# The start of a first attention: its input fetched in three parts, and its value groups divided around the first scores

### Which function is being tuned?

```python
x = x + _L0_xattn_ref(_layernorm(x, axis=-1), ctx_1024, ctx_1024, L0_xattn_Wq, L0_xattn_bq, ...)
...
q = _split_heads(query @ Wq + bq)        # 16 heads of 16, query is the normalised x
k = _split_heads(key_in @ Wk + bk)       # 77 keys of ctx_1024 in each batch
v = _split_heads(value @ Wv + bv)
scores = jnp.einsum('bhqd,bhkd->bhqk', q, k) / jnp.sqrt(jnp.float32(HD))
weights = jax.nn.softmax(scores, axis=-1)
ctx = jnp.einsum('bhqk,bhkd->bhqd', weights, v)
ctx = ctx.transpose(0, 2, 1, 3).reshape(query.shape[0], -1, D)
return ctx @ Wo + bo
```

### Which lines change?

x is fetched in three parts: tile 0 of each batch at once, without waiting for the key weights, then tiles 1 to 3, then tiles 4 to 7. VectorE makes tile 0's statistics before the keys, and tile 0's normalisation between the keys and kbd. TensorE transposes tile 0 and makes its queries between the value groups; the first scores wait for three groups instead of five. Groups 3 and 4 go to banks 4 and 5, and are made in the body for n = 0, ahead of the second scores. The statistics of tiles 1 to 3 and the bias of groups 3 and 4 are done by VectorE at the end of the body for n = -1, the statistics of tiles 4 to 7 at the end of the body for n = 0. The wait for the third group's masking moves from before the pipeline to just before the second subtraction at n = -1.

```diff
--- before.py
+++ after.py
@@ -316,7 +316,9 @@
         OT = ps[:, 6, D:2 * D].rearrange("p (c q) -> p c q", c=2)
         OUT = ps[:, 7, 0:D]
 
-        x_in = [sem(f"x_in{g}") for g in range(2)]
+        x_in = [sem(f"x_in{g}") for g in range(3)]
+        XPARTS = (slice(0, 1), slice(1, TPB // 2), slice(TPB // 2, TPB))
+        UBANK = (0, 1, 2, 4, 5)
         k_in = sem("k_in")
         v_in = sem("v_in")
         q_in = sem("q_in")
@@ -477,10 +479,12 @@
                 for j in parts:
                     nc.gpsimd.tensor_tensor(rstd[:, :, j], rstd[:, :, j], power[:, :, j], ALU.pow).then_inc(done, 1)
 
-            deviations(sA["aggr"], 1, sA["rstd"], 0, (slice(0, 1), slice(1, TPB // 2)))
+            deviations(sA["aggr"], 1, sA["rstd"], 0, XPARTS[0:1])
 
             pool.wait_ge(v_in, 48)
             for g in range(5):
+                if g == 3:
+                    deviations(sA["aggr"], 2, sA["rstd"], 2, XPARTS[1:2])
                 pool.wait_ge(sA["kv_sb"], g + 2)
                 for q in range(4):
                     b, c, j = v_unit(4 * g + q)
@@ -488,7 +492,7 @@
                     last = nc.gpsimd.tensor_tensor(vbd[0:r, b, c, j, :, 0:HD], VTMP[g][0:r, q].rearrange("p (h d) -> p h d", h=HC),
                                                    bcast(vmask[0:r, j], 2, HD), ALU.mult)
                 last.then_inc(sA["vbd_ready"], 1)
-            deviations(sA["aggr"], 2, sA["rstd"], 3, (slice(TPB // 2, TPB),))
+            deviations(sA["aggr"], 3, sA["rstd"], 4, XPARTS[2:3])
             pool.wait_ge(q_in, 64)
 
             def deviation_of(m):
@@ -623,11 +627,11 @@
 
         @block.scalar
         def _(act):
-            for g in range(2):
+            for g, js in enumerate(XPARTS):
+                if g == 1:
+                    act.wait_ge(k_in, 48)
                 for b in range(B):
-                    if g == 0 and b == 0:
-                        act.wait_ge(k_in, 48)
-                    act.dma_start(x[:, b, 4 * g:4 * g + 4, :], io["x"][b, 512 * g:512 * g + 512, :].rearrange("(j p) d -> p j d", p=P)).then_inc(x_in[g], 16)
+                    act.dma_start(x[:, b, js, :], io["x"][b, P * js.start:P * js.stop, :].rearrange("(j p) d -> p j d", p=P)).then_inc(x_in[g], 16)
             act.wait_ge(v_in, 48)
             for b in range(B):
                 for c in range(2):
@@ -916,14 +920,14 @@
 
             def input_stats(g):
                 dve.wait_ge(x_in[g], 32)
-                for j in range(4 * g, 4 * g + 4):
+                for j in range(XPARTS[g].start, XPARTS[g].stop):
                     for b in range(B):
                         last = nc.vector.bn_stats(st_all[:, b, j], x[:, b, j, :])
                 last.then_inc(sA["stats"], 1)
 
             def input_means(g):
                 dve.wait_ge(sA["stats"], g + 1)
-                for j in range(4 * g, 4 * g + 4):
+                for j in range(XPARTS[g].start, XPARTS[g].stop):
                     for b in range(B):
                         last = nc.vector.bn_aggr(mv[:, b, j], st_all[:, b, j])
                 last.then_inc(sA["aggr"], 1)
@@ -932,32 +936,30 @@
                 dve.wait_ge(sA["kv_ps"], g + 2)
                 for q in range(4):
                     b, c, j = v_unit(4 * g + q)
-                    last = nc.vector.tensor_tensor(VTMP[g][0:rows(j), q], ps[0:rows(j), g, P * q:P * q + P], bv[0:rows(j), P * c:P * c + P], ALU.add)
+                    last = nc.vector.tensor_tensor(VTMP[g][0:rows(j), q], ps[0:rows(j), UBANK[g], P * q:P * q + P], bv[0:rows(j), P * c:P * c + P], ALU.add)
                 last.then_inc(sA["kv_sb"], 1)
 
 
+            input_stats(0)
+            input_means(0)
             dve.wait_ge(k_in, 48)
             dve.wait_ge(sA["kv_ps"], 1)
             for c in range(2):
                 last = nc.vector.tensor_scalar(kT[:, c], ps[:, 7, 2 * LK * c:2 * LK * (c + 1)].rearrange("p (b k) -> p b k", b=B),
                                                bk[:, c:c + 1], HD ** -0.5, ALU.add, ALU.mult)
             last.then_inc(sA["kv_sb"], 1)
+            dve.wait_ge(sA["rstd"], 2)
+            normalise(0, 0)
             dve.wait_ge(sA["kv_sb"], 1)
             for c in range(2):
                 for b in range(B):
                     last = nc.vector.tensor_tensor(kbd[:, b, c], bcast(kT[:, c, b], 1, HC), bcast(kmask[:], 2, LK), ALU.mult)
             last.then_inc(sA["kbd_ready"], 1)
-            input_stats(0)
-            input_means(0)
+            normalise(0, 1)
 
             dve.wait_ge(v_in, 48)
-            add_value_bias(0)
-            add_value_bias(1)
-            dve.wait_ge(sA["rstd"], 2)
-            normalise(0, 0)
-            for g in range(2, 5):
+            for g in range(3):
                 add_value_bias(g)
-            dve.wait_ge(sA["vbd_ready"], 3)
 
             def normalise2(n):
                 b, j = tile_at(0, n)
@@ -982,12 +984,11 @@
                     nc.vector.tensor_tensor(pr[:, c].rearrange("p (a h) k -> p a h k", a=4), SA_[:, :, c],
                                             bcast(nmax[:, :, c], 3, LK), ALU.subtract).then_inc(sA["sub_done"], 1)
 
-                if isinstance(i, int) and n == 0:
-                    dve.wait_ge(sA["rstd"], 3)
-                    input_means(1)
-                if isinstance(i, int) and n == 1:
-                    dve.wait_ge(sA["rstd"], 5)
-                if live(i, u + 2):
+                if n == 0:
+                    dve.wait_ge(sA["rstd"], 4)
+                if n == 6:
+                    dve.wait_ge(sA["rstd"], 6)
+                if n >= 0 and live(i, u + 2):
                     normalise(i, u + 2)
                 if live(i, u - 1):
                     wait(dve, sA["o_ps"], n)
@@ -1011,6 +1012,8 @@
                     wait(dve, sA["xo_ready"], n)
                     wait(dve, sA["x1_kept"], n - 1)
                     nc.vector.tensor_tensor(xs[:, b], x[:, b, jj, :].squeeze(1), OUT, ALU.add).then_inc(sA["x1_ready"], 1)
+                if n == -1:
+                    dve.wait_ge(sA["vbd_ready"], 3)
                 if live(i, u + 1):
                     subtract(1)
                 if live(i, u - 1):
@@ -1021,8 +1024,14 @@
                 if n in (NT - 2, NT - 1):
                     for m in range(*BEHIND[n]):
                         normalise2(m)
-                if isinstance(i, int) and n == -1:
+                if n == -1:
                     input_stats(1)
+                    input_means(1)
+                    for g in range(3, 5):
+                        add_value_bias(g)
+                if n == 0:
+                    input_stats(2)
+                    input_means(2)
 
             pipeline(body)
 
@@ -1442,15 +1451,15 @@
             last.then_inc(sA["kv_ps"], 1)
             pe.wait_ge(sA["rep_ready"], 1)
             pe.wait_ge(v_in, 48)
-            for g in range(5):
+
+            def values(g):
                 for q in range(4):
                     b, c, j = v_unit(4 * g + q)
                     for k in range(DK):
-                        last = nc.tensor.matmul(ps[0:rows(j), g, P * q:P * q + P],
+                        last = nc.tensor.matmul(ps[0:rows(j), UBANK[g], P * q:P * q + P],
                                                 ctx_rep[:, k, b].rearrange("p h k -> p (h k)")[:, P * j:P * j + rows(j)],
                                                 wv[:, k, P * c:P * c + P], start=k == 0, stop=k == DK - 1)
                 last.then_inc(sA["kv_ps"], 1)
-            pe.wait_ge(q_in, 64)
 
             def transpose_tile(i, s):
                 m = 2 * i + s
@@ -1486,11 +1495,15 @@
                     last = nc.tensor.matmul(ps[0:E, 2 + p % 2, 0:PAIR * P], gw[:, k, :], xnT2[:, p % 2, k, :], start=k == 0, stop=k == DK - 1)
                 last.then_inc(sB["lg_ps"], 1)
 
+            values(0)
             pe.wait_ge(sA["kv_sb"], 1)
             transpose_tile(0, 0)
+            values(1)
+            pe.wait_ge(q_in, 64)
             queries(0, 0)
+            values(2)
             pe.wait_ge(sA["kbd_ready"], 1)
-            pe.wait_ge(sA["kv_sb"], 6)
+            pe.wait_ge(sA["kv_sb"], 4)
 
             def body(i, u):
                 n = 2 * i + u
@@ -1524,6 +1537,9 @@
                                                     kbd[r, 1 - u, c, 2 * a:2 * a + 2, :].rearrange("p h k -> p (h k)"), start=True, stop=True)
                     last.then_inc(sA["s_ps"], 1)
 
+                if n == 0:
+                    for g in range(3, 5):
+                        values(g)
                 if live(i, u + 1):
                     wait(pe, sA["q_ready"], n + 2)
                     scores()
@@ -1544,6 +1560,8 @@
                     gate(1)
                 if live(i, u + 2):
                     transpose_tile(i, u + 2)
+                if n == 0:
+                    pe.wait_ge(sA["kv_sb"], 6)
                 if live(i, u):
                     transpose_weights(0)
                 if live(i, u - 1):
```

### What did one profiled run look like?

The page is one execution under the profiler, slowest core; times in us unless marked ns, Lnnn a source line. Parts: engine busy times, 40 slices in busy tenths (PEclk is TensorE's granted clock), DMA queues, the critical chain, the costliest instruction groups (busy, mean ns, idle before and its releaser), DMA issues.

```text
span 662.4 us, 12929 instructions
## 1 busy us (share of the span) xinstructions
PE 625.4 (94%) x4480; PEld 569.7 (86%) x4480; DVE 489.1 (74%) x1254; ACT 266.3 (40%) x789; POOL 231.0 (35%) x286
## 2 busy tenths in 40 slices
PE   7589999999979999999889999999999988999996
PEld 7478889867869999999689999999999976888885
DVE  4867777764744789985568978777877865888885
ACT  1246556556335766654113232323233222332322
POOL 0522121223532345430135554454345451221211
PEclk9689999998698999999789999999999987999999
DMA  8990000030021111111300000000000000000000
GB/s 234 348 248 4 1 1 2 1 125 20 0 88 49 49 49 49 41 44 19 125 1 1 1 1 1 1 1 2 1 1 1 1 1 0 18 25 25 17 26 24
DMA packets 24245, 27.30 MB, mean 41 GB/s; under 512 B 4851, under 2 KB 22325, under 8 KB 23925
## 3 DMA queue, kind: packets, MB, share of 16 engines
q1 hardware_dynamic: 20197, 19.26, 9.7%
q0 software_dynamic: 1872, 5.11, 2.9%
q10 hardware_dynamic: 2112, 2.10, 1.0%
HBM read 22.27 MB, written 4.19 MB: 40 GB/s over the span
## 4 chain that ended last, share of the span: by engine, by line
PE 85%; DVE 6%; issue 3%; DMA 3%; POOL 2%; ACT 0%; SPq 0%; POOLq 0%; ACTq 0%; DVEq 0%
PE ps L1871 12%; PE ps L1691 11%; PE ps L1801 10%; PE ps L1779 9%; PE ps L1513 5%; PE ps L1698 5%; PE ps L1788 4%; PE ps L1794 4%; PE ps L1554 2%; PE ps L1471 2%; PE ps L1646 2%; PE ps L1503 2%; PE ps L1769 2%; DMA x<-in_x 1%; PE ps L1679 1%
## 5 line engine op out<-in xcount | busy, mean ns | idle before, releaser
L1801 PE MATMUL ps<-krbd,rot 128*128 128x154 f32 x512 | 78.6, 297 | 0.0
L1691 PE MATMUL ps<-work,b 128*128 128x128 f32 x624 | 73.9, 279 | 0.2 <-issue 0.2
L1691 PEld LDWEIGHTS ps<-work,b 128*128 128x128 f32 x624 | 72.7, 196 | 0.5 <-ACT work L771 0.4
L1801 PEld LDWEIGHTS ps<-krbd,rot 128*128 128x128 f32 x512 | 71.9, 193 | 0.0
L548 POOL DMA_INDIRECT lg_all<-xn_dram,tok_i x39 | 39.5, 1014 | 68.3 <-PE ps L1679 52.7
L582 POOL TENSOR_TENSOR pc<-pc,pmax 128x616 f32<-128x616 f32 x32 | 38.9, 1217 | 59.8 <-DVE pmax L1269 59.8
L771 ACT ACTIVATE work<-ps,bst 128x128 f32<-128x128 f32 x156 | 48.9, 364 | 26.3 <-PE ps L1691 26.3
L578 POOL TENSOR_TENSOR pc<-pc,psm 128x616 f32<-128x616 f32 x32 | 39.8, 1245 | 43.5 <-DVE psm L1277 43.5
L1257 DVE TENSOR_TENSOR rot<-ps,trig 128x512 f32<-128x512 f32 x64 | 43.9, 685 | 6.9 <-PE ps L1788 6.6
L1779 PE MATMUL ps<-vw_hi,pcT_hi 128*128 128x256 f32 (+1 forms) x160 | 48.7, 305 | 0.0
L1779 PE MATMUL ps<-vw_hi,pcT_lo 128*128 128x256 f32 (+1 forms) x160 | 46.3, 290 | 0.0
(11 more groups left out here) (267 smaller groups left out, 1607.2 us busy)
## 6 DMA issues: line engine op xcount, KB each, us to landing
w<-in_L_ffn_w SPq DMA_DIRECT2D x6, 1024.0 KB
x<-in_x ACTq DMA_DIRECT2D x4, 512.0 KB, 9.7
xn_dram<-xng SPq DMA_DIRECT2D x16, 128.0 KB, 1.8
we<-in_L_ffn_We SPq DMA_DIRECT2D x2, 1024.0 KB, 6.6
out<-y SPq DMA_DIRECT2D x16, 128.0 KB, 1.7
trig<-in_c_trig SPq DMA_DIRECT2D x1, 1024.0 KB, 10.0
b<-in_L_xattn_w_out SPq DMA_DIRECT2D x1, 1024.0 KB, 11.0
b<-in_L_ffn_b SPq DMA_DIRECT2D x1, 1024.0 KB, 4.7
```

The costliest lines, as they stand in the source:

```text
L1691: last = nc.tensor.matmul(ps[:, 3 * l + s, P * m:P * m + P], stage[:, s, l, k, P * m:P * m + P], (hx, h1)[l][:, s, k, :], start=k == 0, st ...
L1801: last = nc.tensor.matmul(ps[:, g, 2 * LK * q:2 * LK * (q + 1)], rot[:, g, w, q, :], krbd[:, w, v].rearrange("p a k -> p (a k)"), start=Fa ...
```

### How fast was the old version?

| | |
|---|---|
| time, median of 3 runs | 665.61 us (664.33 to 667.67) |
| the profiled execution's own time, and its span | 664.18 us, 662.4 us |
| busy share of the span | PE 94%, PEld 86%, DVE 74%, ACT 40%, POOL 35% |
| granted TensorE clock over the span | 0.947 of full |
| chain that ended last, by engine | PE 85%, DVE 6%, issue 3%, DMA 3%, POOL 2% |
| x, each of four transfers of 512 KB | 9.7 us from issue to landing, first issue at 5.38 us |
| bo, the last of the four transfers that q_in counts | issued at 6.00 us, landed 7.6 us later |
| period of the attention's pipeline once it runs evenly | 6.78 us a tile (rsum at 41.53, 48.31, 55.10 us) |

### Faster or slower?

Run time went down by 0.8%.

The changed kernel takes 661.86 us (median of 9 executions, 658.55 to 663.98) against 667.67 us (9 executions, 664.33 to 669.27) for the kernel before on the same chip: ratio 0.992, 95% interval 0.9892 to 0.9948. In a second comparison it took 663.49 us against 665.75: ratio 0.9956 (0.9931 to 0.9982). It is faster, by 0.2 to 1.1%.

A forecast was written before the change was run, and what follows sets the result against it. Latency, not TensorE, was taken to bound the kernel where the change acts. First weights 8.3 us earlier, less 1.9 us given back by late statistics, make 6.4 us off 665.61: 659.2 us, range 656.5 to 662.8.

The forecast's parts named there:

- The forecast of the time: Whole kernel: 659.2 us, 656.5 to 662.8, off 665.61; faster by over 0.5% at 0.85, within 0.5% 0.12, slower 0.03.
- what the start gains is kept to the end: From the start to the kernel's end: the whole gain, 6.4 us, stays, since the even pipeline and all behind are unchanged.
- The first scores: Start, after group 2 ends at 17.7 us and its bias is added: scores begin at about 18.7 instead of 23.09 us.
- the weights of the first tile are applied from about 31 us: After groups 3 and 4 under the first softmax and second scores near 26 us: about 31 instead of 39.34, 8.3 earlier.
- the late statistics give back 1.9 us: VectorE, before the fourth tile's normalisation and first reciprocal: statistics of 2.70 us and about 1.2 make both 1.9 us late.
- the forecast for the first reciprocal: First tile's reciprocal sums, at 41.53 us before: 8.3 us earlier weights less 1.9 us of late statistics, 6.4 us.
- The clock: Gaps before queries and first scores bring TensorE's clock to 0.50 earlier; groups 3 and 4 take 8.7 us: 666, no gain.

### Why was the prediction right in direction and range, and wrong in its parts?

**The main cause.** The time fell (661.86 us, ratio 0.992; 663.49 us, ratio 0.9956 in a second comparison) because tile 0 of each batch no longer waits for the whole first part of x. Before, 512 KB for each batch, issued behind the key weights, landed at 14.5 us, and then came eight statistics (2.72 us), the deviations, GpSimd's masks of three value groups (4.35 us) and the second normalisation (2.99 us), all ahead of the first maximum (VectorE's, over the first scores) at 27.66 us. The chain of the kernel before:

```profile
14.54 2.72 DVE st_all L921 x8
...
20.37 4.35 POOL vbd L488 x12
...
24.75 2.99 DVE xn L910
27.74 1.36 DVE nmax L976
```

In the changed kernel that maximum began at 18.96 us. With the early fetch and preparation of tile 0 undone alone, every link from the first maximum on came 5.0 us later and the time was back at the kernel before's, 665.45 against 665.73 us (ratio 0.9989, 0.996 to 1.0018). With the early fetch and preparation alone, and all five value groups ahead of the scores, the ratio was 0.993 and in a second comparison 0.9948: the changed kernel's own. So the early fetch, with the preparation that it allows, carries the gain that can be measured; the two were not undone one by one.

**The forecast of the time, 659.2 us (656.5 to 662.8), over 0.5% faster: held once of twice.** 661.86 us lies within it. The 663.49 us of the second comparison lies outside, and is 0.44% faster. The kernel before itself had medians of 667.67 and 665.75 us in the two comparisons, so 1.9 us of the difference between a gain of 5.8 and one of 2.3 us lie in that kernel.

**The forecast that what the start gains is kept to the end: right with the clock held, not without.** (The reciprocal of a tile is VectorE's, of the tile's softmax sums, once its weights are applied.) With spare transposes holding TensorE's clock at 1.00 in the start of both kernels, the second reciprocal came 5.72 us earlier with the change, the last of the attention 5.56 us (134.11 and 139.67), and the median time was 6.2 us lower (657.3 and 663.47 us). Without them the two profiles of the changed kernel were 4.55 and 2.79 us ahead of the kernel before's at the second reciprocal, 2.98 and 1.37 us at the last (138.41 and 140.02 against 141.39 us), and 2.5 and 0.5 us at the end of the span. From the second reciprocal to 81 us the pipeline ran at 6.78 us a tile in every profile; what went missing went at the end of the attention.

**The first scores, forecast at 18.7 us: near, but by another road.** They began at 18.09 us. The forecast had value groups 0 and 1 end at 12 us and the queries wait for their weights until 13.6. The groups ended at 14.40 us and the queries followed without a wait; in the second profile they waited 0.3 us. Group 2 and its bias came last, as forecast. But the scores did not set the pace before: 4.6 us lay between them (23.09 us) and the first maximum, which waited for the masks and the normalisation above. So the maximum came 8.7 us earlier and the scores 5.0.

**The step that the weights of the first tile are applied from about 31 us, 8.3 us earlier: missed.** They were applied from 32.83 us, 6.3 us earlier (39.17 before, both by the timeline). The forecast followed TensorE and VectorE and left out a buffer: the biased values of groups 3 and 4 lie where ScalarE will write the transposed weights. GpSimd had first to make the deviations of tiles 1 to 3 and then to mask both groups (2.96 us, to 29.10 us), and ScalarE waited for it until 29.12 us. With those values in other memory and that wait gone, the weights were applied from 30.60 us, as forecast; TensorE's idle stretch from 28 to 30 us was filled, its clock stayed at 1.00 from 24 to 50 us, and the reciprocals came at 34.28 and 41.06 us instead of 35.74 and 43.76. This is also why moving groups 3 and 4 behind the scores is worth so little: in the profile with all five ahead the scores came 2.8 us later, and the reciprocal only 1.4, the second 0.16.

**The step that the late statistics give back 1.9 us: too large for this start.** Left out, they moved the first reciprocal by 0.47 us, the rest being covered by the application of the weights, which ended only at 35.2 us. Being late by the wait above, it hid them. Where that wait was gone, the application ended at 32.92 us and the reciprocal came 1.4 us behind it. How 2.70 and 1.2 us of work became 1.9 us is not worked out in the forecast. Two errors of 2.0 and 1.4 us nearly cancelled, which was luck: the forecast for the first reciprocal was 6.4 us earlier, and it came 5.8 us earlier.

**The clock: named as the danger, not put into the sum.** It took a part, not the whole, and in the changed kernel not where the forecast had looked for it. That was the gap before the first scores, with groups 3 and 4 at half clock behind it; in both profiles of the changed kernel the clock stayed at 1.00 to 28 us and fell in the idle stretch behind the ScalarE wait. In the version with other memory for groups 3 and 4 it did what the forecast feared: it was at 0.56 and 0.58 from 20 to 24 us, while they were made. The tile behind the first reciprocal took 8.02 us instead of 6.78, at a clock of 0.58 from 36 to 38 us, so the second came 4.55 us earlier; in a second profile of the same program 8.81 us, and only 2.79 us earlier. Against the same kernel with its gaps filled the changed kernel loses 2.9 and 4.65 us at that point; the kernel before, by its profile, 1.7. At the end of the first attention the clock fell again in both profiles of the changed kernel, the first one's line first:

```profile
132.00:136.00 4.00, 4.00 (x17) 3.32 (x17) 1.78 (x7) 1.73 (x6) 2.00 (x3) 0.59 0.47 154
```

```profile
132.00:136.00 4.00, 3.66 (x23) 3.24 (x23) 2.55 (x9) 2.04 (x6) 2.00 (x3) 0.75 0.42 136
```

In the kernel before the same window was at 1.00. The last tile took 7.19 and 7.04 us there, and 5.78 before: 1.4 and 1.3 us of what was not kept. Whether the change makes such falls likelier isn't settled: one at that place showed in four of the ten profiles of this case, both of the changed kernel among them, and none in its version with filled gaps, whose clock fell behind the attention instead (0.69 from 152 to 156 us).

### What carries over to other kernels?

Ask of a first transfer what the first tile needs, and fetch that alone: the landing of 4 tiles of each batch held VectorE, GpSimd's queue and TensorE's queries together, and with one tile of each, prepared early, everything from the first maximum on came 5 us earlier. Before moving work behind a critical point, follow its results through every engine that touches them and every buffer they share; here two value groups went off the path to the scores and came back onto the path to the weights as a wait of ScalarE for GpSimd. Where gains are under 1%, take two profiles of a program before reading a difference of 2 us from one: equal programs differed by 1.76 and 3.7 us at the second tile.

### What did the runs show of the hardware that had not been expected?

VectorE's normalisation of 128 by 256 elements takes 0.40 us. In the kernel before, begun 0.10 us after GpSimd's last eight masks, it took 2.99 us, and ended 0.15 us behind the last of them (spans on GpSimd are rough). The timeline of the kernel before:

```profile
24.65 2.94 POOL L488 TENSOR_TENSOR vbd<-prT,vmask 128x128 f32<-128x128 f32 x8
```

```profile
19.40 0.40 DVE L910 TENSOR_SCALAR xn<-x,mv,rstd 128x256 f32<-128x256 f32 x1
...
24.75 2.99 DVE L910 TENSOR_SCALAR xn<-x,mv,rstd 128x256 f32<-128x256 f32 x1 [2.57 <-POOL vbd L488]
```

With TensorE's clock held at 1.00 it took 3.00 us again. The Trainium skill, "SBUF — State Buffer", section "Who interferes with whom", says that such an operation of VectorE, when it uses both of its port pairs, and one of GpSimd exclude each other for a whole instruction. The kernel before would fit that with one addition: the one instruction of VectorE stood behind a run of GpSimd's. The changed kernel shows that it need not. There the normalisation of a later tile began 0.07 us after the same eight masks and took 0.48 us:

```profile
26.11 2.98 POOL L492 TENSOR_TENSOR vbd<-prT,vmask 128x128 f32<-128x128 f32 x8
26.18 0.48 DVE L914 TENSOR_SCALAR xn<-x,mv,rstd 128x256 f32<-128x256 f32 x1 [0.17 <-POOL rstd L480]
```

It took 0.48 us in the second profile of that kernel too, and at most 0.63 us beside such masks in its variants. So the 2.99 us is real and the cause is likely the masks, but what made it last through all eight isn't shown. The change moved the kernel's second normalisation to 12.72 us, where GpSimd was idle, and it took 0.41 us. That is part of the 8.7 us by which the first maximum came earlier, but not of the 5 us of the early fetch: with the fetch undone alone the same normalisation ran beside masks and took 0.49 us.

The second thing is the clock: the same program, at the same place, ran from 30 to 40 us at 0.50 in one profile and at 0.82 in another.
